# Two-input forms of VectorE's small score scalings, and another split of the FFN input, in a graph attention and expert kernel

### Which function is being tuned?

```python
# x: (1024, 256) of one core, layer-normalised first; L = 3 layers, D = 256
for l in range(L):
    si, sj = x @ attn_w[l, :d], x @ attn_w[l, d:]
    scores = si[:, None] + sj[None, :] + attn_b[l]
    scores = where(scores >= 0, scores, 0.2 * scores)
    scores = where(mask, scores, -inf)
    attn = softmax(scores, axis=-1)
    h = layernorm(x + attn @ x, g1[l], beta1[l])
    ff = gelu(h @ W1[l] + b1[l]) @ W2[l] + b2[l]        # 256 -> 1024 -> 256
    x = layernorm(h + ff, g2[l], beta2[l])
# then a norm, one 256x256 product, two experts (256 -> 1024 -> 256) and one last product with gelu
```

### Which lines change?

Two columns of constants are set up once on VectorE: `zero_row` (all 0) and `rise_row` (all 1 - SLOPE). The scaling of `s_ij`, the scalings in `columns` and the sum and product that make `c8` become operations with two tensor inputs, the second of them a constant column. Other scalings with one tensor input (of weights' constants, of 128 x 256 tiles) stay as they are.

The FFN input `inT` was made so: ScalarE scaled and shifted the turned tile from PSUM into the high part; VectorE scaled the same PSUM tile, subtracted the high part, wrote the difference to SBUF and added the shift into the low part. Now ScalarE scales and shifts the tile in place in PSUM, waits for that, and copies it to the high part; VectorE does one subtraction from PSUM.

```diff
-                step(dve.tensor_scalar(s8[:, a:b], s_ij[:, a:b, 1], 1.0 - SLOPE, None, ALU.mult))
-                step(dve.tensor_scalar(s2[:, a:b], s_ij[:, a:b, 1], SLOPE, None, ALU.mult))
-                dve.tensor_scalar(c8[:, a:b], s_ij[:, a:b, 0], attn_bias[:, l:l + 1], 1.0 - SLOPE, ALU.add, ALU.mult)\
+                step(dve.scalar_tensor_tensor(s8[:, a:b], s_ij[:, a:b, 1], 1.0 - SLOPE, zero_row[:, a:b], ALU.mult, ALU.add))
+                step(dve.scalar_tensor_tensor(s2[:, a:b], s_ij[:, a:b, 1], SLOPE, zero_row[:, a:b], ALU.mult, ALU.add))
+                dve.scalar_tensor_tensor(c8[:, a:b], s_ij[:, a:b, 0], attn_bias[:, l:l + 1], rise_row[:, a:b], ALU.add, ALU.mult)\
                     .then_inc(cols_ready, 1)
...
                 dve.wait_ge(hT_high, u * KD + d + 1)
-                n = step(dve.scalar_tensor_tensor(hT_rest[:, d], turn_bank[d][:, 0:U], norm_col[:, l, 0, d:d + 1],
-                                                  inT[:, half, 0, d], ALU.mult, ALU.subtract))
-                need(n)
-                dve.tensor_scalar(inT[:, half, 1, d], hT_rest[:, d], norm_col[:, l, 1, d:d + 1], None, ALU.add)\
-                    .then_inc(hT_low, 1)
+                dve.tensor_tensor(inT[:, half, 1, d], turn_bank[d][:, 0:U], inT[:, half, 0, d], ALU.subtract).then_inc(hT_low, 1)
...
-                    dve.tensor_scalar(s_ij[:, t], s_mid[:, t], rstd[:, 1, t:t + 1], None, ALU.mult).then_inc(s_ready, 1)
+                    dve.scalar_tensor_tensor(s_ij[:, t], s_mid[:, t], rstd[:, 1, t:t + 1], zero_row[:, 0:2], ALU.mult, ALU.add)\
+                        .then_inc(s_ready, 1)
...
+            step(dve.memset(zero_row[:], 0.0))
+            step(dve.memset(rise_row[:], 1.0 - SLOPE))
...
                 for d in range(KD):
+                    bank = turn_bank[d][:, 0:U]
                     act.wait_ge(turn_done, u * KD + d + 1)
-                    act.activation(inT[:, half, 0, d], turn_bank[d][:, 0:U], ACT.Identity,
-                                   scale=norm_col[:, l, 0, d:d + 1], bias=norm_col[:, l, 1, d:d + 1]).then_inc(hT_high, 1)
+                    act.activation(bank, bank, ACT.Identity, scale=norm_col[:, l, 0, d:d + 1], bias=norm_col[:, l, 1, d:d + 1])\
+                        .then_inc(hT_scaled, 1)
+                    act.wait_ge(hT_scaled, u * KD + d + 1)
+                    act.activation(inT[:, half, 0, d], bank, ACT.Copy).then_inc(hT_high, 1)
```

More of the change, by code:

```diff
@@ L114, in adj_ffn_kernel @@
         act_tick = sb("act_tick", [P, 1])
+        zero_row = sb("zero_row", [P, NT])
+        rise_row = sb("rise_row", [P, NT])
         far_col = sb("far_col", [P, 1])
@@ L190, in adj_ffn_kernel @@
         turn_done = sem("turn_done")
+        hT_scaled = sem("hT_scaled")
         hT_high = sem("hT_high")
```

### What did one profiled run look like?

One profiled execution on the slowest core, in us unless ns is written; L12 is line 12 of the kernel. 1 busy time (PEld: TensorE's weight loads), 2 busy tenths in 40 slices (PEclk: granted clock), 3 DMA queues, 4 the chain that ended last, 5 costly groups with the idle time before them and its releaser, 6 DMA issues. The chain is left out here.

```text
span 381.3 us, 5365 instructions; the slowest of 8 cores (374.7 to 381.3 us)
## 1 busy us (share of the span) xinstructions
PE 317.3 (83%) x1776; PEld 219.1 (57%) x1776; DVE 304.2 (80%) x776; ACT 211.1 (55%) x334; POOL 211.8 (56%) x299
## 2 busy tenths in 40 slices
PE   0355899779899698989799969898969899899996
PEld 0343788427547576754564757675447386355485
DVE  2876798899999988978999998897896867774521
ACT  1392569367374337667527433766732873765842
POOL 1372584298515756739951575677998962920000
PEclk9999999999999879999899987999989999999999
DMA  5899500311110000011311000300050000000101
GB/s 143 306 239 284 153 2 3 111 60 52 55 56 2 0 0 3 0 57 28 138 57 56 2 0 0 111 2 0 26 196 0 3 1 2 1 2 0 47 10 55
DMA packets 12843, 21.54 MB, mean 56 GB/s; under 512 B 1424, under 2 KB 9744, under 8 KB 12688
## 3 DMA queue, kind: packets, MB, share of 16 engines
q1 hardware_dynamic: 12816, 21.21, 17.6%
HBM read 20.15 MB, written 1.05 MB: 56 GB/s over the span
## 5 line engine op out<-in xcount | busy, mean ns | idle before, releaser
L1222 PE MATMUL work<-inT,w1s 128*128 128x512 f16 x384 | 88.4, 380 | 13.4 <-ACT hid L956 7.5
L1180 PE MATMUL agg<-X,prob 128*128 128x257 f32 x288 | 76.5, 422 | 4.0 <-ACT prob L931 3.8
L1246 PE MATMUL ff<-w2s,prob 128*128 128x256 f16 x576 | 69.3, 279 | 8.8 <-DVE prob L584 8.2
L1222 PEld LDWEIGHTS work<-inT,w1s 128*128 128x128 f16 x384 | 35.8, 98 | 63.4 <-ACT hid L956 17.0
L1180 PEld LDWEIGHTS agg<-X,prob 128*128 128x128 f32 x288 | 59.4, 213 | 16.3 <-ACT prob L931 7.0
L1246 PEld LDWEIGHTS ff<-w2s,prob 128*128 128x128 f16 x576 | 56.6, 100 | 20.3 <-DVE prob L584 11.1
L956 ACT ACTIVATE hid<-work,bias1s 128x512 f32<-128x512 f32 x64 | 43.5, 682 | 31.5 <-PE work L1222 16.0
L317 POOL TENSOR_TENSOR prob<-prob,nbr_t 128x512 f32<-128x512 f32 x40 | 48.3, 1232 | 19.5 <-DVE prob L525 19.5
L584 DVE TENSOR_TENSOR prob<-hid,prob 128x512 f16<-128x512 f32 x64 | 53.2, 845 | 6.3 <-ACT prob L962 6.0
L886 ACT ACTIVATE h<-h,shift,rstd 128x256 f32<-128x256 f32 x48 | 27.7, 594 | 48.7 <-DVE shift L449 48.7
L300 POOL TENSOR_TENSOR var_e<-mv,eps_row 128x1 f32<-128x1 f32 (+1 forms) x66 | 19.4, 294 | 60.4 <-DVE mv L565 24.5
(11 more groups left out here) (131 smaller groups left out, 492.8 us busy)
## 6 DMA issues: line engine op xcount, KB each, us to landing
chunk<-in_w SPq DMA_DIRECT2D x20, 512.0 KB, 3.3
prob<-in_adj SPq DMA_DIRECT2D x8, 512.0 KB, 10.4
row_s<-in_rows SPq DMA_DIRECT2D x1, 1536.0 KB, 21.6
X<-in_x SPq DMA_DIRECT2D x2, 512.0 KB, 7.0
nbr<-in_x SPq DMA_DIRECT2D x1, 1024.0 KB, 5.2
attn_row<-in_attn_rows SPq DMA_DIRECT2D x1, 512.0 KB, 6.3
out<-nbr_t SPq DMA_DIRECT2D x2, 256.0 KB, 2.1
out<-nbr_t SPq DMA_DIRECT2D x4, 128.0 KB, 1.9
```

Source lines behind the costliest of these rows:

```text
L1180: ins = pe.matmul(sum_bank[half][r][:, 0:D + 1], prob[:, 1 - half, t, r * P:(r + 1) * P], X[:, t, :], start=(t == 0 or bool(near) and t == ...
L1222: ins = pe.matmul(work[k % 2][:, 0:U], w1s[:, slot, i, d, k * P:(k + 1) * P], inT[:, half, j, d], start=(d == 0 and i + j == 0), stop=(d = ...
L1246: ins = pe.matmul(ff[r % 2][:, 0:D], hid[:, k, i, r * P:(r + 1) * P], w2s[:, slot, j, k], start=(k == 0 and i + j == 0), stop=(k == KH - 1 ...
```

### How fast was the old version?

| | |
|---|---|
| time before, median of 3 runs | 381.73 us (381.42 to 383.21) |
| span of the profiled execution, slowest core | 381.3 us (the cores: 374.7 to 381.3) |
| TensorE matmul busy | 317.3 us, 83% |
| VectorE busy | 304.2 us, 80%, 776 instructions |
| ScalarE busy | 211.1 us, 55%, 334 instructions |
| GpSimd busy | 211.8 us, 56%, 299 instructions |
| VectorE busy from 80 to 92 us | 11.96 of 12.00 us |
| VectorE busy from 112 to 140 us | 25.87 of 28.00 us, TensorE 22.90 us at a granted clock of 0.88 |
| VectorE busy from 220 to 240 us | 17.97 of 20.00 us, TensorE 15.14 us at a granted clock of 0.83 |
| VectorE busy from 320 to 381 us | 31.65 of 61.00 us, TensorE 56.97 us |

### What was predicted before the run?

It took VectorE, nearly always busy, to bound the three layers and TensorE the last 60 us. Savings of 4 + 1 + 1 + 2.5 - 1 = 7.5 us gave 374.2 us, range 370.5 to 378.5 us.

### Faster or slower?

The kernel now needs 1.6% less time.

The changed kernel takes 376.93 us (median of 4 runs, 375.84 to 377.78). The kernel before takes 382.47 us in 4 runs beside it (381.42 to 383.53). The ratio is 0.9844, with a 95% interval of 0.982 to 0.9867: 1.6% faster, some 6 us. In some executions of any of these kernels, the one before included, one die or both show a lower granted clock and a time some per cent longer, and all medians and ratios here leave such executions out. The time lies inside the predicted range, 2.7 us above the predicted 374.2 us.

What follows compares the result with a forecast made beforehand.

Steps and rivals of the forecast that it cites:

- 6 us from the scalings: Small scalings made two-input: 4 us for the two passages together, 1 us for the start, 1 us for the A halves.
- 1.5 us from the split: FFN input, three layers: 2.5 us from 12 operations of 675 ns taken off VectorE, less 1 us for delayed norms.
- The one-input form from SBUF waits for GpSimd and the two-input form does not: Small scalings: one-input `s_ij` averages 476 ns, two-input of the same size 242; all 16 save about 3.8 us.
- In the passages these savings add up on a serial VectorE chain: Passage from 119 to 133 us: scaling savings add to about 3 us; 4 us counted for the two passages together.
- The split in the A halves: Start of half A's FFN: last low part about 1.1 us earlier, TensorE's start some 0.4 us later; 2.5 us over three layers.
- ScalarE's price, 0.4 us a layer and 1 us for delayed norms: FFN input: 12 added ScalarE copies of about 0.7 us delay TensorE's start some 0.4 us; delayed norms cost 1 us.
- the case against: ScalarE's pass, wait and copy delay first FFN product and half B's norms 1.5 us at each of six halves: about 384 us.
- The last 60 us belong to TensorE: End of the kernel: TensorE has the last 60 us, and the change does not act there.

### Why the time came out so, and where the prediction was right and wrong

The main cause: the new split takes one VectorE operation of 675 ns out of each of the 12 low parts of the FFN input, two to a half. In the three A halves TensorE waited for these low parts: between its first FFN matmul and the first gelu it stood idle for 0.94, 1.65 and 1.63 us (medians of the cores), and for 0, 0.48 and 0.15 us in the changed kernel. In the B halves of the first two layers the operations taken out had stood in VectorE's list in front of work that TensorE needed. With the split alone the kernel took 378.4 us against 383.58 for the kernel before (ratio 0.9874), and with the scalings alone 383.48 (ratio 1.0005). With one VectorE pass of 680 ns added to each of the 12 places in the changed kernel, it took 384.04 us: all of the gain was gone.

The forecast was 374.2 us, as 6 us from the scalings plus 1.5 us from the split. The time, 376.93 us, fell in its range by luck, as two wrong terms nearly made up for each other: the first measured 0 us and the second about 5 us (383.58 to 378.4).

- **"The one-input form from SBUF waits for GpSimd and the two-input form does not": wrong, and this is the step that failed.** The two-input scaling of `s_ij` took 486 ns on average, against 476 for the one-input form. The prediction took its evidence from a two-input operation of the same size that averaged 242 ns. That one, which makes `s_mid`, mostly runs beside small GpSimd operations alone, those on the one column of `rstd`. In the trace of the kernel before, over all cores, it took 221 ns in the 120 cases in which GpSimd had nothing of 256 columns or more under way at its start, and 558 ns in the 8 cases in which it had. The form was not what made the difference; the neighbour was. Other pairs sort the operations by where their inputs lie (medians over all cores; "wide" is a GpSimd operation of 256 columns or more; the second row is of the changed kernel, the others are of the kernel before):

| operation of VectorE, tensor inputs | no wide GpSimd operation under way when it starts | one under way |
|---|---|---|
| `s_ij`, one from SBUF, one-input form | 224 ns | 635 ns |
| `s_ij`, two from SBUF, two-input form (changed kernel) | 220 ns | 605 ns |
| `h` from `near_sum` and `X`, two from SBUF | 480 ns | 1250 ns |
| low hidden part, two from SBUF | 684 ns | 1206 ns |
| `h` from PSUM and `X`, one from SBUF | 480 ns | 480 ns |
| first operation of the old split, PSUM and SBUF | 745 ns | 739 ns |
| statistics of `h` before the first norm, one from SBUF | 412 ns | 412 ns |

  When the second operand of these scalings came from PSUM instead, `s_ij` took 0.22 us beside the same GpSimd operation of 1.15 us. The Trainium skill, "GPSIMD Engine Reference", section Specifications, says that GpSimd's SBUF interfaces are shared with VectorE, with contention for VectorE instructions in a 2-port mode or with two SBUF inputs. The trace agrees with the second kind (480 against 1250 ns, and 0.22 us once one input was in PSUM); for the one-input form it shows the wait (224 against 635 ns) but not the mode in which it ran. By that rule the change swapped one kind of contention for the other.

- **"In the passages these savings add up on a serial VectorE chain": wrong too.** With the wait taken away from these scalings in the passages (the operand from PSUM), the kernel took 377.42 us, a ratio of 0.9851, which is no better than the changed kernel's 0.9844. Part of the wait moved to the next operation with two SBUF inputs: the `shift` behind `s_ij` went from 0.15 to 0.90 us. The 1.3 us saved in `columns` ended at TensorE. It turns the guard's columns 5.59 us after the last `s_ij` (5.58 in the changed kernel), whether the guard is done at 4.48 or at 5.31 us, since 16 aggregation matmuls stand in front and TensorE's granted clock is down: 0.81 over the stretch in all eight cores with the PSUM operand and in six of the changed kernel's, where 1.0 is 2.4 GHz. In the changed kernel's other two cores, at 1.00, TensorE did wait for the guard. A busy VectorE was read as the engine that ends the passage, and the wait that ends last had not been looked for.

- **The split in the A halves: the mechanism was right, the size too small.** Forecast were 1.1 us earlier for the last low part in each layer, less 0.4 us of TensorE's start, and 2.5 us over three layers, where these two figures make 2.1. From TensorE's first FFN matmul to the first gelu the medians of the cores fell from 2.79 to 1.63, from 3.50 to 2.33 and from 3.47 to 1.82 us: 4.0 us in all. 1 us of it was given back inside the third layer's first FFN, where the lead fell from 5.87 to 4.85 us: half A now came so early that GpSimd was still at its additions to the input tiles when the statistics of half B's third tile were ready. Its `rstd` started 2.40 us behind the first gelu instead of 1.39, and the norm that needs it stands in ScalarE's list in front of the third gelu, which came 3.95 us behind the first instead of 2.94.

- **ScalarE's price, 0.4 us a layer and 1 us for delayed norms: not there.** With ScalarE's second pass left out the kernel took 377.51 us (ratio 0.9853), no faster. TensorE's first FFN matmul of the first layer came no later than before (70.50 against 70.52 us, medians of the cores), and what it then waited for was VectorE's low part. That is also why the case against did not come about, in which ScalarE's two passes delay every half while TensorE sets the pace (384 us).

- **The B halves: left out of the sum, and worth 1.5 to 2.6 us.** There VectorE's two operations stood in its list in front of a sum that frees a PSUM bank for TensorE, and in the first layer the second low part came late for the product: in the slowest core it began 0.17 us after TensorE's first matmul (99.67 against 99.50 us), and in the changed kernel 0.34 us ahead of it (97.44 against 97.78 us). With the split in the A halves only the kernel took 379.63 us (ratio 0.9906), where the whole change's ratio gives 377.0 us on the same chip. By the traces the gain of the B halves is 0.9 us in the first layer, 0.6 us in the second and nothing in the third.

- **"The last 60 us belong to TensorE": right.** The lead over the kernel before is 4.90 us at the first gelu of the first expert and 4.90 us at the last VectorE operation.

These terms nearly add up to the 4.9 us of the traces: 4.0 us in the A halves and 1.5 us in the B halves, less the 1.0 us given back. The other 0.4 us lie between the last `s_ij` of layers 1 and 2 and TensorE's first FFN matmul behind it (0.2 us each). The granted clock from 2 us before that `s_ij` to 7 us behind it was lower in the kernel before, 0.62 in four of its cores in layer 1 and in five in layer 2, against none and one in the changed kernel; whether that is the reason is not shown.

### What carries over to other kernels?

Compare two forms of an operation only where the neighbours are doing the same: sort the instances by what GpSimd is doing at their start before a mean is called the price of a form. An extra constant operand in SBUF did not free VectorE from GpSimd; one in PSUM did, but the wait may move to the next operation with two SBUF inputs. And the engine with 90% busy time is not yet the one that ends the stage: look for what each engine's list has in front of the hand-over, here TensorE's aggregations in the passages and VectorE's low part at each start of an FFN.

### What was not expected of the hardware?

One-input operations from SBUF differ among themselves: the scalings met GpSimd (224 against 635 ns), while the statistics over 128x256 elements did not (412 against 412 ns). A one-input pass over 128x512 elements took 680 ns from PSUM with f32 output; from SBUF with f16 output, as the second operation of the old split, it took 486 ns with no wide GpSimd operation under way, 852 ns with one (medians), and up to 981 ns. So the source that is faster alone was the slower one beside GpSimd. The Trainium skill, "VectorE: DVE Perf Modes", section "Why PSUM operands drop a tier", says that the mode with both SBUF read ports is closed to a PSUM operand; 486 against 680 ns agrees in direction, though here the output type differs as well.
